# Attention with relative positions on one core: query loads spread over five steps of a group

## The diff under test

Each of the five query loads of group `gg + 2` is issued behind the value and key tiles of one step: the two query pairs in steps 0 and 1, the query parts in step 2, the two class constants in steps 3 and 4. VectorE masks the pairs at the start of step 4 instead of step 2. The loads ahead of the first group also stand in another order.

```diff
-            def load_q(g, g2):
+            def load_query(g, g2):
                 row = dr["qs"][ds(g, 1), :].rearrange("a (p n) -> (a p) n", n=W)
                 sp.dma_start(qst[0:QROWS, g2, :], row).then_inc(S[f"q{g2}"], 16)
-                for cl in range(2):
-                    at = QROWS + cl * PARTS
-                    src = dr["cs"][ds(g, 1), cl].rearrange("a q h l -> (a q) (h l)")
-                    sp.dma_start(qst[at:at + PARTS, g2, :], src).then_inc(S[f"q{g2}"], 16)
-                for q in range(2):
-                    src = bass.AP(dr["qp"].tensor, (g * 2 + q) * (DK * W), [[0, 8], [W, DK], [1, W]])
-                    sp.dma_start(qbd[:, g2, q], src).then_inc(S[f"qbd_load{g2}"], 16)
+
+            def load_constants(g, g2, cl):
+                at = QROWS + cl * PARTS
+                src = dr["cs"][ds(g, 1), cl].rearrange("a q h l -> (a q) (h l)")
+                sp.dma_start(qst[at:at + PARTS, g2, :], src).then_inc(S[f"q{g2}"], 16)
+
+            def load_pair(g, g2, q):
+                src = bass.AP(dr["qp"].tensor, (g * 2 + q) * (DK * W), [[0, 8], [W, DK], [1, W]])
+                sp.dma_start(qbd[:, g2, q], src).then_inc(S[f"qbd_load{g2}"], 16)
...
             def body(gg, g2, ahead):
                 for j in range(NI):
-                    if j == 0 and ahead == 2:
-                        sp.wait_ge(S["scored"], START + (gg + 1) * NI)
-                        load_q(gg + 2, g2)
                     load_value(gg, gg % NI, j)
                     p = j + NX + KEY_LEAD
                     if ahead and p < NI:
                         load_key(gg + 1, (gg + 1) % NI, p, START + (gg + 1) * NI + p + 1 - NK)
                     elif ahead == 2:
                         load_key(gg + 2, (gg + 2) % NI, p - NI, START + (gg + 2) * NI + p - NI + 1 - NK)
-
-            load_q(0, 0)
-            load_q(1, 1)
+                    if ahead == 2 and j == 0:
+                        sp.wait_ge(S["scored"], START + (gg + 1) * NI)
+                    if ahead == 2 and j < 2:
+                        load_pair(gg + 2, g2, j)
+                    elif ahead == 2 and j == 2:
+                        load_query(gg + 2, g2)
+                    elif ahead == 2 and j < 5:
+                        load_constants(gg + 2, g2, j - 3)
+
+            for g in range(2):
+                load_query(g, g)
+                for part in range(2):
+                    load_constants(g, g, part)
+                    load_pair(g, g, part)
...
                 for j in range(NI):
-                    if ahead == 2 and j == 2:
+                    if ahead == 2 and j == 4:
                         diagonal(gg + 2, g2)
```

## The program it belongs to

```python
scores = jnp.einsum('bhld,bhrd->bhlr', Q, K) * scale
scores = scores + jnp.einsum('bhld,lrd->bhlr', Q, rel_k)
attn = jax.nn.softmax(scores, axis=-1)
out = jnp.einsum('bhlr,bhrd->bhld', attn, V)
out = out + jnp.einsum('bhlr,lrd->bhld', attn, rel_v)
```

## Baseline

| | before |
|---|---|
| median of three runs (lowest, highest) | 4229.9 us (4219.7, 4232.9) |
| profiled execution: its own time, its span | 4224.65 us, 4223.0 us |
| busy in the whole span: TensorE, VectorE, ScalarE | 3081.2, 3082.5, 2272.2 us |
| busy from 1500 to 3900 us: TensorE, VectorE, ScalarE | 2035.0, 2027.7, 1680.2 us |
| mean granted TensorE clock from 1500 to 3900 us | 0.97 |
| DMA engines' mean busy share from 1500 to 3900 us | 0.44, 120 GB/s |
| VectorE's masking in that stretch | 102 operations, two for a group, 684 ns each |
| loads of a query pair, keys, values | 256, 192, 68 KB each |

### One profiled run, no edit

The page is one execution under the profiler, slowest core; times in us unless marked ns, Lnnn a source line. Parts: engine busy times, 40 slices in busy tenths (PEclk is TensorE's granted clock), DMA queues, the critical chain, the costliest instruction groups (busy, mean ns, idle before and its releaser), DMA issues. The chain is left out here.

```text
span 4223.0 us, 214016 instructions
## 1 busy us (share of the span) xinstructions
PE 3081.2 (73%) x89508; PEld 2550.2 (60%) x89508; DVE 3082.5 (73%) x3648; ACT 2272.2 (54%) x2665; POOL 816.7 (19%) x1300
## 2 busy tenths in 40 slices
PE   4775662603888898778888887888888789888622
PEld 2332441303677787667777766777777678777612
DVE  3665552395888788888878898888789888888712
ACT  1111220123776666777766676666667767666600
POOL 0112223200112211221112212211122121112300
PEclk9887776756899999999999998999999899999956
DMA  5665211315444444444444444444444444444243
GB/s 101 155 152 147 60 50 61 100 37 170 125 124 118 109 119 115 130 123 120 124 109 118 117 121 127 120 116 117 115 116 127 125 128 120 114 120 118 63 138 105
DMA packets 570030, 482.70 MB, mean 114 GB/s; under 512 B 204614, under 2 KB 437311, under 8 KB 568853
## 3 DMA queue, kind: packets, MB, share of 16 engines
q1 hardware_dynamic: 525974, 446.17, 38.6%
q0 software_dynamic: 38912, 19.01, 1.8%
q10 hardware_dynamic: 4224, 4.19, 0.3%
HBM read 394.07 MB, written 77.23 MB: 112 GB/s over the span
## 5 line engine op out<-in xcount | busy, mean ns | idle before, releaser
L1181 ACT ACTIVATE slots<-spp 128x1024 f32<-128x1024 f32 x1024 | 1049.2, 1026 | 898.2 <-PE spp L992 896.4
L1259 DVE TENSOR_TENSOR mxr<-mxr,slots 128x1024 f32<-128x1024 f32 x896 | 1093.5, 1220 | 313.1 <-ACT slots L1181 309.7
L1265 DVE TENSOR_TENSOR slots<-slots,mb 128x1024 f32<-128x1024 f32 x1024 | 1246.6, 1219 | 43.2 <-ACT mb L1192 39.1
L1185 ACT ACTIVATE slots<-slots 128x1024 f32<-128x1024 f32 x1024 | 1082.7, 1058 | 1.8 <-DVE slots L1265 1.2
L1240 POOL DMA_DIRECT2D relative_sums<-rsum x1024 | 577.4, 564 | 2530.0 <-DVE rsum L1286 2385.3
L992 PE MATMUL spp<-qst,kt 102*128 102x64 bf16 x16384 | 677.3, 195 | 240.3 <-DVE qbd L1277 195.7
L1001 PE MATMUL spp<-qbd,tks 128*128 128x64 f16 x23040 | 786.7, 192 | 61.1 <-issue 60.3
L1039 PE MATMUL pvps<-slots,vt 128*17 128x128 f32 x16384 | 670.3, 281 | 175.4 <-ACT slots L1185 91.8
L992 PEld LDWEIGHTS spp<-qst,kt 102*128 102x128 bf16 x16384 | 565.8, 99 | 349.3 <-issue 330.7
L1001 PEld LDWEIGHTS spp<-qbd,tks 128*128 128x128 f16 x23040 | 729.3, 97 | 73.4 <-issue 71.7
L1030 PE MATMUL ro<-tvs,slots 128*32 128x64 f32 x30720 | 582.7, 225 | 159.8 <-DMA vt<-v_rows 93.8
(11 more groups left out here) (168 smaller groups left out, 2284.2 us busy)
## 6 DMA issues: line engine op xcount, KB each, us to landing
kt<-k_parts SPq DMA_DIRECT2D x1024, 192.0 KB
vt<-v_rows SPq DMA_DIRECT2D x1024, 68.0 KB, 2.5
qbd<-q_pair SPq DMA_DIRECT2D x128, 256.0 KB
kt<-in_sel SPq DMA_DIRECT2D x1024, 12.0 KB
relative_sums<-rsum POOLq DMA_DIRECT2D x1024, 4.0 KB, 2.3
v_rows<-vs SPq DMA_DIRECT2D x48, 272.0 KB, 3.6
q_parts<-part SPq DMA_DIRECT2D x96, 128.0 KB, 2.0
k_parts<-part SPq DMA_DIRECT2D x96, 128.0 KB, 2.0
```

Source lines behind the costliest of these rows:

```text
L1181: nc.scalar.activation(slot(g2, SCORE[m]), spp[:, m % 2], ACT.Copy).then_inc(S["stored"], 1)
L1185: nc.scalar.activation(slot(g2, USE[m]), slot(g2, USE[m]), ACT.Exp).then_inc(S["prob"], 1)
L1259: nc.vector.tensor_tensor(mx[:], mx[:], slot(g2, SCORE[m]), ALU.max).then_inc(S["mxd"], 1)
L1265: nc.vector.tensor_tensor(tile, tile, mb[:, g2], ALU.subtract).then_inc(S["sub"], 1)
```

## On the chip

The kernel now needs 1.2% less time.

| | before | after |
|---|---|---|
| median of four runs each (lowest, highest) | 4224.9 us (4219.7, 4232.9) | 4171.0 us (4154.8, 4199.7) |
| ratio, 95% interval | | 0.9878 [0.9851, 0.9904] |
| profiled execution, span | 4223.0 us | 4172.8 us |
| mean granted TensorE clock, whole span | 0.895 | 0.902 |

The kernel became faster by 54 us, 1.2%. The forecast was 4158 us (4095 to 4215), faster.

The account below looks back on a forecast made before the run. No engine is full in the attention stage; holes reaching VectorE, such as each group's first value tile, were taken to bound it. Of 96 us waits, 72 us gained: 4230 less 72 is 4158 us, between 4095 and 4215.

Parts of the forecast that it names:

- The hole and its place: Attention stage, a group's first value tile: TensorE waits 77.1 us in 26 waits, about one per loop pass of two groups.
- About 4.9 us earlier, so that nearly all of this wait should go: SyncE's loads at a group's start: value tile issued first, at 2530.07 instead of 2535.03, removing nearly all of TensorE's wait.
- The next tiles also come no later than before: SyncE's load order: the value tiles after a group's first are issued no later than before; no size given.
- The sum: Attention stage: 1.5 us a group, 96 us over 64 groups, three quarters of it, 72 us, taken as gain.
- VectorE gave the gain back: VectorE in the attention stage: has 252.1 us of waits for stored scores to give back, so most gain passes through.
- The way to slower: Loads behind value tiles 0 to 4: late or delaying, TensorE loses some 2 us more per group, about 4350 us; slower 0.09.

## Looking back

### Why the prediction was right in direction and range, and which of its terms was off

**Main cause.** Before the change, the 716 KB of query loads for a coming group stood directly ahead of the group's first value tile in the order of the loads, 512 KB of them in two pair loads, and TensorE stood idle until that tile landed: 90.6 us in 31 waits from 1083 to 3950 us, nearly all of the attention stage. After the change TensorE never waits for a group's first tile there. Two runs show that the bytes were the larger part of this. With the same five loads at the same place but each row cut to 64 of 1024 elements, so that the value tile was issued just as late, the kernel took 4160.9 us, ratio 0.9819 [0.9801, 0.9837], though it moves fewer bytes altogether. With only the two pair loads moved behind the tiles of steps 0 and 1, and the other three loads left ahead, it took 4181.4 us, 0.9875 [0.9848, 0.9903], not to be told from the whole change, 0.9878 [0.9851, 0.9904]; that run moves every byte, but it also took 1.9 us off the issue time ahead of the tile (3.05 us instead of 4.96). The Trainium skill, DMA: Bandwidth & Descriptors, section Queues, rings and completion order, says that each DMA engine consumes the descriptors of a ring in ring order; these traces agree, for a value tile behind all of the bytes was used 5.36 us after its issue in the mean of the waits, and behind the cut loads 2.36 us.

**The hole and its place: right.** The prediction took the wait for the first value tile of a group, about once in a loop pass of two groups, as what the change removes. It was removed. The count of one in a pass was partly chance: 20 of the 31 waits, 73.6 of the 90.6 us, are in groups at the head of a pass of SyncE's loop, and 11, with 17.0 us, in the second group of a pass. At the head SyncE also pauses for over 3 us, and after the change it still does, but with the value tile first behind it. That tile is then used 8.5 us after its issue (median), where it had landed after 1.8 us.

**"About 4.9 us earlier, so that nearly all of this wait should go": the wait went, but as a reason this step was incomplete.** It counted the time in which SyncE issued the query loads and left out the time in which their bytes moved, which kept the tile from landing for another 2.8 us (4.85 us from issue to landing at the heads of the passes with all bytes ahead, 2.08 us with few). With few bytes and the late issue, the waits for value tiles were 30.2 us instead of 90.6. And with few bytes in both, the spread order had a ratio of 0.9797 and the one piece 0.9819, with overlapping intervals. So the early issue is worth little once the bytes are gone. With the bytes in place the tile comes earlier by both, and no run tells how much each then gives.

**"The next tiles also come no later than before": true of the issue order, but not enough.** The second value tile now has one 256 KB pair ahead of it, and TensorE waits 13.8 us for second tiles, where it never did before, and 23.4 us for value tiles of all steps (1083 to 3950 us). Before, the second tile had time to land while TensorE stood waiting for the first: in one pass it was issued at 2538.17, TensorE started on the first tile at 2539.90, and the second landed at 2541.14 and was not used before 2543.12. With the query loads in one piece behind tile 0 the waits at tile 1 are nearly all there is: 80.3 us, and 4222.0 us, ratio 0.9973 [0.9958, 0.9989]. Putting one tile ahead moves the hole; spreading the loads closes most of it.

**The sum: its first term left out what came back.** The prediction took 96 us of waits to be removed in all groups and three quarters of them, 72 us, as gain. Before the change the whole execution has 93.8 us of them, so the size was right; but 24.1 us of waits for value tiles are there after it (21.3 and 2.8 us), mostly at the second tile, which the prediction put at nothing. Removed, net, were 70 us. The profiled span fell by 50 us (4223.0 to 4172.8) and the medians differ by 54 us, which is again near three quarters. That the share came out is partly luck: it was an estimate, the runs after the change lie between 4154.8 and 4199.7 us, and in other runs the share is another. With few bytes at the old place 60 us fewer waits gave 72 us of time, with few bytes in the spread order 48 us fewer gave 86 us.

**VectorE gave the gain back, as the prediction said.** Its waits for stored scores were 303.7 us before and 254.4 after, 49 us less where the profiled span fell by 50. They follow the profiled span better than the waits for value tiles do: they fell by 72 us with few bytes at the old place (span 67 us shorter), by 82 us with few bytes in the spread order (81 us) and by 35 us with only the pairs behind (35 us). With the masking back at step 2 they do not fit as well (45 and 30 us).

**The way to slower (late query parts, delayed tiles): it did not come about.** With the masking put back to step 2 over the spread loads the kernel took 4179.6 us, 0.9858 [0.9841, 0.9876], and VectorE waited for the pairs only twice, 6.7 us: the pairs are there even two steps earlier. The masking moved alone, over the old loads, gave 0.9999 [0.9983, 1.0015]. The delay of the tiles behind the pairs exists, but at 24 us over 64 groups it is far from 2 us a group.

**What stays open.** As said, cutting the bytes gained more than the waits for value tiles lost, in either order. The bytes thus seem to cost time in some other way too. TensorE's idle time at the relative score products (line 1001) for which no releaser is shown was 60.3 us before, 79.7 with the spread loads and 56.8 with the spread loads cut; the cause was not tried.

### What to carry to other kernels

When a small transfer that an engine will wait for is issued behind large ones that nobody needs soon, count the bytes ahead of it, and not only the issues: compare its time from issue to use at that place with the usual one. Putting the urgent tile first is not enough if the next one is nearly as urgent; place the large loads one by one between the urgent ones. Which of them should go first, no run here tried; the 256 KB pairs went first, and the waits that came back are mostly behind the first of them. Cutting a load's rows while keeping its issue is a cheap experiment that tells issue time from bytes, though its results are wrong, and the bytes are then gone altogether and not only from the place in question.

### What the runs showed of the hardware

- A 68 KB value tile was used 2.36 us after its issue (mean of 11 waits) behind five loads of 45 KB in all, 3.99 us in an example behind one 256 KB load and a key tile's 204 KB, and 5.36 us (mean of 31 waits) behind 716 KB, each where TensorE stood waiting for it.
- SyncE issued nothing for about 3.3 us at the head of a pass of its loop (2415.25 to 2418.53 after the change, 2526.82 to 2530.07 before; medians of 30 passes 3.3 and 3.1 us) and for another 1.5 to 1.8 us behind the first load there, whichever load that was. At the border of groups inside a pass the median is 0.5 and 0.2 us. What it does in that time the trace does not show.
- Cutting the rows of a load from 2 KB to 128 bytes, with the number of rows kept, left its issue time on SyncE as it was: two pair loads took 1.54 us with either.
